# Causal attention in pairs of heads on the two row halves of TensorE

## What was changed

Two heads now form a pair, one on rows 0 to 63 and one on rows 64 to 127; queries and both kinds of keys are stored by pairs, and each product runs over the 64 rows of its half. The mask is added by two products over 64 rows in place of one over 128. A pair's first products come in three *fills* of two banks, and there are two such buffers; VectorE takes the maxima of both heads in one instruction. The second products of a pair are six, alternately for the two heads, into two banks in place of three (one per head); ScalarE takes four exponentials of 512 columns and one of 2 x 256. The value products of four heads follow in one piece in every second pair. The four small products of v become one slot, and one subtraction moves from VectorE to GpSimd. The core of the diff, TensorE's and ScalarE's order:

```diff
-    GR = 32
+    GR = 64
-    S1A, S1B, S1C, S2A, OUTB, MISC = 0, 1, 2, 3, 6, 7
+    S1, S2, OUTB, MISC = 0, 4, 6, 7
+    FILLS, SECONDS = 3 * PAIRS, 6 * PAIRS
...
         @block.scalar
+            def exps(b, p):
+                if p % 2 == 0 and not (isinstance(b, int) and b == 0 and p < PAIRS // 2):
+                    act.wait_ge(in_out, b * GROUPS + p // 2 - 1)
+                e = 2 * p % HALF
+                n = b * SECONDS + 6 * p
+                for i in range(4):
+                    lo = BANK * (i // 2)
+                    act.wait_ge(in_second, n + i + 1)
+                    nc.scalar.activation(ex[:, e + i % 2, lo:lo + BANK], PS[:, S2 + i % 2, :],
+                                         ACT.Exp).then_inc(exp_done, 1)
+                act.wait_ge(in_second, n + 6)
+                nc.scalar.activation(ex[:, e:e + 2, 2 * BANK:EX], PS[:, S2:S2 + 2, 0:EX - 2 * BANK],
+                                     ACT.Exp).then_inc(exp_done, 2)
...
         @block.tensor
+            def fill(b, p, i, par):
+                n = b * FILLS + 3 * p + i
+                if not (isinstance(b, int) and b == 0 and p == 0 and i < 2):
+                    pe.wait_ge(max_done, n - 1)
+                buf = S1 + 2 * ((3 * p + i) % 2)
+                tiles = (((3, 0),), ((2, 0),), ((1, 0), (0, 3 * P)))[i]
+                for at, (t, c0) in enumerate(tiles):
+                    for e in range(2):
+                        rows = slice(e * GR, (e + 1) * GR)
+                        nc.tensor.matmul(PS[:, buf + e, c0:c0 + (t + 1) * P], q[rows, par, p, t * P:(t + 1) * P],
+                                         k1[rows, par, p, 0:(t + 1) * P], start=(at == 0), stop=False,
+                                         skip_group_check=True)
+                for t, c0 in tiles:
+                    for a in range(2):
+                        for e in range(2):
+                            rows = slice(e * GR, (e + 1) * GR)
+                            last = nc.tensor.matmul(PS[:, buf + e, c0 + t * P:c0 + (t + 1) * P], pick[rows, a, :],
+                                                    mask_ts[rows, a, :], start=False, stop=(a == 1),
+                                                    skip_group_check=True)
+                last.then_inc(in_first, 1)
+
+            def second(b, p, i, par):
+                n = b * SECONDS + 6 * p + i
+                if not (isinstance(b, int) and b == 0 and p == 0 and i < 2):
+                    pe.wait_ge(exp_done, n - 1)
+                e = i % 2
+                rows = slice(e * GR, (e + 1) * GR)
+                for at, (j, c0) in enumerate((((0, 0),), ((1, 0), (3, 3 * P)), ((2, 0),))[i // 2]):
+                    last = nc.tensor.matmul(PS[:, S2 + e, c0:c0 + S - j * P], k2[rows, par, p, j * P:(j + 1) * P],
+                                            q[rows, par, p, j * P:S], start=(at == 0), stop=True,
+                                            skip_group_check=True)
+                last.then_inc(in_second, 1)
...
+            def out_part(b, gr, par):
...
+                for j in range(T):
+                    for g in range(NG):
+                        h = gr * NG + g
+                        last = nc.tensor.matmul(PS[g * VW:(g + 1) * VW, OUTB, j * P:S], v[:, par, j, h, :],
+                                                ex[:, h % HALF, EXC[j]:EXC[j] + S - j * P],
+                                                start=(j == 0), stop=(j == T - 1), skip_group_check=True)
+                last.then_inc(in_out, 1)
...
+            def step(n, kind):
+                par, nxt = kind % 2, (kind + 1) % 2
+
+                def ahead(p, i):
+
+                    if p + 1 < PAIRS and kind + 1 < B:
+                        fill(n + 1, p + 1, i, nxt)
+                    elif p + 1 == PAIRS and kind + 2 < B:
+                        fill(n + 2, 0, i, par)
+                for p in range(PAIRS):
+                    here = 0 <= kind < B
+                    if kind + 1 < B:
+                        fill(n + 1, p, 2, nxt)
+                    if here:
+                        second(n, p, 0, par)
+                        second(n, p, 1, par)
+                    ahead(p, 0)
+                    if here:
+                        second(n, p, 2, par)
+                        second(n, p, 3, par)
+                    ahead(p, 1)
+                    if here:
+                        second(n, p, 4, par)
+                        second(n, p, 5, par)
+                    name, m = use_at(n, kind, p, 0)
+                    if name:
                         run_use(name, batch_of(name, n), m)
+                    if p >= 2 and p % 2 == 0 and here:
+                        out_part(n, p // 2 - 1, par)
+                    if p == 0 and 1 <= kind <= B:
+                        out_part(n - 1, GROUPS - 1, nxt)
+                    name, m = use_at(n, kind, p, 1)
+                    if name:
+                        run_use(name, batch_of(name, n), m)
...
         @block.vector
+            def largest(b, p, i):
+                dve.wait_ge(in_first, b * FILLS + 3 * p + i + 1)
+                buf = S1 + 2 * ((3 * p + i) % 2)
+                hf, hh = p // (PAIRS // 2), 2 * p % HALF
+                for t, c0 in (((3, 0),), ((2, 0),), ((1, 0), (0, 3 * P)))[i]:
+                    last = nc.vector.tensor_reduce(nmax[:, hf, t, hh:hh + 2], PS[:, buf:buf + 2, c0:c0 + (t + 1) * P],
+                                                   AX.X, ALU.max, negate=True)
+                last.then_inc(max_done, 1)
```

More of the change, by code:

```diff
@@ L1110, in phase_geometric_attention, with put @@
     ROWS = len(TERMS) * D
-    GR = 32
-    NG = P // GR
+    GR = 64
     HALF = H // 2
-    SL = NG
-    VW = 32
+    PAIRS = H // 2
+    SETS = H // 2
+    NG, VW = 4, 32
+    GROUPS = H // NG
     EX = T * (T + 1) // 2 * P
     NEG = -1e30
-    S1A, S1B, S1C, S2A, OUTB, MISC = 0, 1, 2, 3, 6, 7
+    S1, S2, OUTB, MISC = 0, 4, 6, 7
+    FILLS, SECONDS = 3 * PAIRS, 6 * PAIRS
     BF16 = mybir.dt.bfloat16
     def plan(n):
[L1124 to L1128, removed]
+        us = [[] for _ in range(2 * PAIRS)]
+        def put(p, late, name):
+            us[2 * p + late].append(name)
         if 0 <= n < B:
-            put(c1=0, back0=10, back1=14)
+            put(0, 1, "c1")
+            put(4, 0, "back0")
+            put(6, 0, "back1")
         if 1 <= n <= B:
-            put(back2=1, back3=5, turn=6, out=7)
+            put(0, 0, "back2")
+            put(2, 0, "back3")
+            put(3, 1, "turn")
+            put(5, 1, "out")
         if n + 1 < B:
-            put(c0=9)
+            put(4, 1, "c0")
         if n + 2 < B:
-            put(xnT=2, proj=3, v0=11, v1=12, v2=13, v3=15)
+            put(1, 1, "xnT")
+            put(2, 1, "proj")
+            put(3, 0, "v")
         return us
-    START = ["xnT", "proj", "v0", "v1", "v2", "v3"]
+    START = ["xnT", "proj", "v"]
     def n_uses(n):
-        return sum(len(u) for u in plan(n).values())
-    def place_of(k, name):
-        return [u for us in plan(k).values() for u in us].index(name)
+        return sum(len(u) for u in plan(n))
     def misc_base(n, k):
@@ L1152, in misc_base, with use_at, use_of @@
         return (n - 1) * n_uses(1) + misc_base(1, 1)
+    def use_at(n, k, p, late):
+        us = plan(k)
+        if not us[2 * p + late]:
+            return None, 0
+        return us[2 * p + late][0], misc_base(n, k) + sum(len(u) for u in us[:2 * p + late])
+    def use_of(n, k, name):
+        order = [u for us in plan(k) for u in us]
+        return misc_base(n, k) + order.index(name)
     with ExitStack() as ctx:
@@ L1235, in write_stack @@
                 sp.wait_ge(stack_written, b * (2 * len(TERMS) * 16) + 2 * len(TERMS) * 16).then_inc(stack_passed, 1)
[L1237 to L1243, removed]
             def load_qk(b, par, hf):
                 if not (isinstance(b, int) and b < 2):
-                    sp.wait_ge(in_second, (b - 2) * (2 * H) + (hf + 1) * H)
-                s0, s1 = hf * SL // 2, (hf + 1) * SL // 2
-                for g in range(NG):
+                    sp.wait_ge(in_second, (b - 2) * SECONDS + (hf + 1) * (SECONDS // 2))
+                s0, s1 = hf * SETS // 2, (hf + 1) * SETS // 2
+                for g in range(2):
                     rows = slice(g * GR, g * GR + ROWS)
[L1252 to L1255, removed]
+                    for dst, a in ((q, 0), (k1, 1), (k2, 1)):
+                        sp.dma_start(dst[rows, par, s0:s1, :],
+                                     stack[b, a, 2 * s0 + g:2 * s1:2].rearrange("s r n -> r s n")
+                                     ).then_inc(qk_loaded[hf], 16)
             def move_c(b, par, hf):
@@ L1262, in move_c @@
                 sp.wait_ge(c_written, b * 32 + (hf + 1) * 16)
-                for g in range(NG):
-                    sp.dma_start(qx[g * GR + ROWS:g * GR + ROWS + 3, par, hf * HALF + g:(hf + 1) * HALF:NG, :],
```

(230 more changed lines are left out.)

193 lines of the change are left out of this document (51 added, 142 removed).

## The computation

```python
q3 = (x @ wq).reshape(b, t, h, 3)        # x is layer-normalised; 16 heads
k3 = (x @ wk).reshape(b, t, h, 3)
v = (x @ wv).reshape(b, t, h, 8)
scores = q3 . k3 * scale + (q3 . dir_h)[:, None] * (k3 . dir_h)[None, :]
scores = where(causal, scores, -inf)     # 512 x 512 per head
out = (softmax(scores) @ v).reshape(b, t, c) @ wo     # added to x
```

## The kernel as it stood

| what | value |
|---|---|
| time, median of 3 runs | 2554.55 us (2554.26 to 2555.06) |
| the profiled execution's own time | 2555.55 us |
| its span | 2553.8 us |
| busy in the span: TensorE, VectorE, ScalarE, GpSimd | 87%, 75%, 57%, 53% |
| mean granted TensorE clock | 0.944 |
| TensorE clock in 1600 to 1700 us, 74.21 us of it busy | 0.89 |
| first products (L1457), mean of one | 304 ns, x1024 |
| mask products (L1459), mean of one | 221 ns, x1024 |
| second products (L1480), mean of one | 301 ns, x1024 |
| value products (L1504), mean of one | 444 ns, x2048 |
| maxima (L1571), mean of one | 479 ns, x1024 |
| exponentials (L1377, L1379), mean of one | 597 and 805 ns, x256 each |

### One profiled run, no edit

How to read it: one execution, slowest core, us unless ns; L and a number is a source line. 1 busy time by engine, 2 the same in 40 slices (tenths; PEclk the granted TensorE clock), 3 DMA queues, 4 the chain that set the end, 5 groups by cost and what they waited for, 6 DMA issues and landing times. The chain is left out here.

```text
span 2553.8 us, 43849 instructions
## 1 busy us (share of the span) xinstructions
PE 2215.7 (87%) x13121; PEld 1126.4 (44%) x13121; DVE 1927.2 (75%) x3685; ACT 1455.3 (57%) x3027; POOL 1359.5 (53%) x1250
## 2 busy tenths in 40 slices
PE   5778787689999999999999999947999999999848
PEld 2444444234444444444444444423555555555334
DVE  4888788487887787787877877757888888878373
ACT  3444443266676666666666666612666666666521
POOL 6899997365555566655556665122444444444320
PEclk8898899599999999999999999968999999999969
DMA  3000000000000000000000000002111111111062
GB/s 78 1 0 0 0 0 1 14 1 1 0 0 0 0 0 0 0 0 0 0 0 0 0 0 1 1 16 61 56 49 49 55 43 58 40 58 41 4 247 83
DMA packets 69160, 61.11 MB, mean 24 GB/s; under 512 B 10305, under 2 KB 60609, under 8 KB 69089
## 3 DMA queue, kind: packets, MB, share of 16 engines
q1 hardware_dynamic: 67936, 59.43, 7.5%
q10 hardware_dynamic: 1152, 0.79, 0.2%
HBM read 42.62 MB, written 17.56 MB: 24 GB/s over the span
## 5 line engine op out<-in xcount | busy, mean ns | idle before, releaser
L678 POOL TENSOR_TENSOR b_vprod<-b_xvg,b_wv 128x2560 f32<-128x2560 f32 x62 | 277.8, 4481 | 453.5 <-DVE b_wv L933 451.0
L725 ACT ACTIVATE b_probT<-banks 128x512 f32<-128x512 f32 x512 | 306.1, 598 | 324.0 <-PE banks L814 323.6
L1571 DVE TENSOR_REDUCE c_nmax<-banks 128x1 f32<-128x512 f32 (+3 forms) x1024 | 426.4, 479 | 75.1 <-PE banks L1459 72.9
L904 DVE TENSOR_REDUCE b_nmax<-banks 128x2 f32<-128x1024 f32 x256 | 312.2, 1220 | 192.1 <-PE banks L804 186.9
L714 ACT ACTIVATE b_prob<-banks,b_nmax 128x512 f32<-128x512 f32 x512 | 352.6, 689 | 18.6 <-DVE b_nmax L904 17.6
L814 PEld LDWEIGHTS banks<-ident,b_prob 128*128 128x128 f32 x2048 | 229.5, 141 | 263.2 <-issue 187.6
L814 PE MATMUL banks<-ident,b_prob 128*128 128x128 f32 x2048 | 313.4, 280 | 7.1 <-ACT b_prob L714 2.6
L1330 POOL TENSOR_SCALAR_AFFINE_SELECT c_ex<-c_ex 128x384 f32<-128x384 f32 x256 | 133.6, 522 | 331.9 <-ACT c_ex L1379 331.1
L825 PE MATMUL banks<-b_probT,b_v 128*64 128x512 f32 x1024 | 277.3, 620 | 30.6 <-issue 21.8
L804 PE MATMUL banks<-b_k,b_q 64*128 64x512 f32 x1024 | 292.2, 648 | 3.5 <-ACT b_prob L714 2.8
L1377 ACT ACTIVATE c_ex<-banks 128x512 f32<-128x512 f32 x256 | 152.9, 597 | 180.7 <-PE banks L1480 177.3
(11 more groups left out here) (233 smaller groups left out, 4046.9 us busy)
## 6 DMA issues: line engine op xcount, KB each, us to landing
d_w<-in_L_ffn_w SPq DMA_DIRECT2D x16, 1024.0 KB, 14.4
c_stack<-c_parts SPq DMA_DIRECT2D x192, 64.0 KB, 1.9
c_k<-c_stack SPq DMA_DIRECT2D x64, 96.0 KB
c_qx<-c_stack SPq DMA_DIRECT2D x128, 48.0 KB
c_k<-c_stack SPq DMA_DIRECT2D x128, 48.0 KB
x<-in_L_attn_x SPq DMA_DIRECT2D x16, 256.0 KB, 2.8
out<-x SPq DMA_DIRECT2D x16, 256.0 KB, 3.2
c_qx<-c_shifts SPq DMA_DIRECT2D x128, 6.0 KB
```

The costliest lines, as they stand in the source:

```text
L678: own.only(nc.gpsimd.tensor_tensor(vprod[:, :, :, :], xvg[:, i, 0:VC].rearrange("p (a e k) -> p a e k", a=1, e=E).to_broadcast([P, H, E, DH]),
L725: nc.scalar.activation(probT[:, hh, i, :], PS[:, TURN + hh, :], ACT.Copy).then_inc(turned_taken, 1)
L904: nc.vector.tensor_reduce(nmax[:, pr % 2, i, :], PS[:, 2 * (i % 2):2 * (i % 2) + 2, :], AX.X, ALU.max, negate=True).then_inc(max_ready, 1)
L1571: nc.vector.tensor_reduce(nmax[:, hf, i, hh:hh + 1], PS[:, bank, c0:c0 + (i + 1) * P], AX.X, ALU.max, negate=True).then_inc(max_done, 1)
```

## Timing with the edit

Slower: a run takes 5.2% more time than it did.

The changed kernel takes 2688.49 us (median of 4 runs, 2682.19 to 2691.05) against 2554.81 us beside it: 1.0518 times as long, 95% interval 1.0498 to 1.0538, or 134 us more. The profiled execution has a span of 2680.5 us, against 2553.8 us.

The account below looks back on a forecast made before the run. TensorE was taken to bound the third phase; batches of 43.4 us against 41 gave +38 us over 16 batches, a lower clock another 10 to 15 us, so 2605 us was predicted, range 2550 to 2660.

Parts of the forecast that it names:

- The sum of a batch: Third phase, TensorE per batch: 8 x (2.9 + 0.4) + 4 x 2.5 + 7 = 43.4 us, against 41 before.
- the term for the clock: Third phase: TensorE's idle gaps may lower its clock, put at another 10 to 15 us.
- The batches: Third phase: 43.4 us per batch against 41, over 16 batches +38 us.
- The start: Start of the third phase: the prediction's sum gave it no term.
- The strongest way to the other side: Third phase: exponentials under 0.60 us apart, small products in ScalarE waits; batch 37 us, kernel about 2490; chance of faster 0.18.
- The saving: Third phase: two heads' products side by side on row halves, some 7 us per batch less pure TensorE work.

## Review

### Why the prediction had the direction right and the size wrong

**The main cause.** The kernel is slower because the new order makes TensorE wait for ScalarE inside each pair and pay the rest outside that wait. From a pair's first second product to its last it is held 2.84 us, since six products share two banks and each must wait for the exponential two before it. Cutting four of the five exponentials of a pair in half, with every product kept, took 2688.5 us down to 2626.7 us: ScalarE's pieces set the pace. Putting three of the four blocks of value products into this hold gave 2650.6 us; the same blocks outside it 2666.2 us. With the low clock and the jumps at the edge of the batch repaired (the value products in two blocks behind each pair, TensorE's program without a loop) the kernel still took 2640.5 us, 86 us more than before.

**The sum of a batch held, in part by luck.** I had put eight holds of 2.9 us, eight third fills of 0.4 us, 10 us of value products and 7 us of small products, 43.4 us in all, against 41 us before. One batch of the repaired kernel, at full clock, took 44.8 us: holds 23.8 us, a wait of 1.07 us for the keys included, third fills 3.4 us, value products 9.7 us, small products 7.8 us; the batch before took 41.6 us. The hold came out at 2.84 us because two errors cancel: its four exponentials took 2.16 us, not 4 x 0.60, and behind them TensorE needed 0.27 us more, not 0.1.

**The step that failed** was the term for the clock: "the idle gaps may also lower the clock, which I put at another 10 to 15 us". Two costs at the edge of the batch together were worth 48 us, 2688.5 us against 2640.5 us with both repaired:

- The clock. The last pair of a batch has neither value products nor small products. Behind it TensorE ran at half clock at the edge of the batches shown; the mean granted clock from 1850 to 2390 us fell from 1.00 to 0.92, and one piece of value products took 3.49 us in place of 2.30. With the value products in two blocks behind each pair, so that this one has some too, the clock was 0.96 and the kernel took 2666.2 us, 22 us less; with 2.2 us of useless products in that pair the clock was 0.97 and the kernel took 2677.7 us, still 10.8 us less.
- The jump. At each of the five jumps back of TensorE's loop it stood still for 3.7 to 5.3 us, with no releaser. With its program written out alone the stops went and the kernel took 2674.0 us, 14.5 us less. I had not foreseen this at all.

Two smaller terms were short as well. The batches were put at 38 us more. In the repaired kernel the fifteen distances from the first batch's end to the last one's are 60 us longer than before: 45 us of it in the first twelve, whose mean is 45.3 us, and 15 us in the last three, which I had not priced apart. The start was put at nothing: that kernel's first batch ends 25 us later. How this divides between the first step's clock and its order was not tried.

**The strongest way to the other side** was that exponentials follow one another more tightly than 0.60 us and small products fall into the waits. The first half of it came true: an exponential of 512 columns has a mean of 594 ns, but the four of a pair took 2.16 us, 0.54 us each. The second half did not: the small products stand behind the hold.

**The saving was real.** Two products of 512 columns on the two row halves took 0.21 us together, and one over all rows had taken 0.22 us. But it fell into the hold, where TensorE waits anyway; only the shorter third fill is on its path.

### What to carry to other kernels

Before products are made faster, ask how many banks lie between the producer and its consumer: with two banks and six pieces, the producer's order runs at the consumer's pace, and all it has to do besides must be placed inside that wait in pieces that fit. When an engine that was full gets idle stretches, price the clock from its rows at either level and look at the emptiest stretch of the loop, not at the mean. Give the first and the last batches terms of their own in the sum. And look at the jump back of a loop whose body has grown: the row of instruction transfers tells whether it is brought in anew.

### What the runs showed of the hardware that was not expected

A loop of two batches on TensorE had 1,636 recorded instructions before (740 products, as many weight loads, and 156 others) and did not stop at its jump; with 1,937 (868, 868 and 201) it stopped for 3.7 to 5.3 us at each one, and the instruction transfers of the whole kernel rose from 38 to 89 packets, against 75 with the loop written out. The Trainium skill, "Runtime: NRT & Kernel Launch", section "Instruction fetch mechanics", states that TensorE's instruction memory holds 2048 instructions and is refilled in blocks of 256, and that a taken branch whose target is not in the current window of two such blocks must fetch it first. The stops, and the 38 packets inside the loop between 1900 and 2300 us, agree with such a fetch. The window of two blocks does not agree: the loop before is longer than that too, and between 1900 and 2300 us it jumped back without a stop and without one instruction transfer. Where the limit lies was not measured: 1,937 is still below the section's 2048.

The clock fell not only at the jumps: in the kernel without a loop its mean from 1850 to 2390 us was 0.94, and only blocks of work in the emptiest pair, together with the written-out program, brought it to 0.99.
